# Expert-softmax reciprocals broadcast by DMA through HBM in place of TensorE transposes

### What does this kernel compute?

```python
def _moe_attn(x, Wq, Wk, Wv, Wo, Wsel_v, Wsel_o):
    q = _rope(jnp.einsum('bsd,hdp->bhsp', x, Wq))
    k = _rope(jnp.einsum('bsd,hdp->bhsp', x, Wk))
    gv = _gate(x, Wsel_v)
    v = jnp.einsum('bsd,bhse,hedp->bhsp', x, gv, Wv)
    att = jax.nn.softmax(jnp.einsum('bhsp,bhtp->bhst', q, k) / np.sqrt(P), axis=-1)
    o = jnp.einsum('bhst,bhtp->bhsp', att, v)
    go = _gate(x, Wsel_o)
    return jnp.einsum('bhsp,bhse,hepd->bsd', o, go, Wo)
...
x + _L0_attn_ref(xn, ...) + _L0_ffn_ref(xn, ...)   # the latter: _ln(src + _moe_attn(src)), then the feed-forward part
```

### What does the change do?

`R` and `RD` are gone, with the wide tile. `RECIP` writes the eight reciprocals of a partition to a tile of 32 columns, and VectorE transposes its 32x32 blocks. SyncE stores eight pieces of 4 partitions x 32 elements to HBM (`spread_rden`, after the second load of `go`), then issues the second load of `xx` and that of `gv`, waits for the eight stores, and loads the two heads' 512 reciprocals, each broadcast over 64 partitions, to the tile `scale` (`load_scale`). `ON` waits for these two loads and multiplies by `scale` instead of the PSUM bank.

```diff
@@ -31,10 +31,10 @@
 
 
 PRO, FIRST, INNER, LAST, TAIL = range(5)
-BEHIND = ("R", "AT", "AC", "ON", "U", "UH", "UL", "J", "YA")
+BEHIND = ("AT", "AC", "ON", "U", "UH", "UL", "J", "YA")
 AHEAD = ("P", "V", "QK", "ST", "QH", "QL", "SO", "RP", "RS", "PA", "PB", "VN", "SQ", "SK")
 
-PE_FILL = [[("R", 0), ("AT", 0), ("AC", 0)],
+PE_FILL = [[("AT", 0), ("AC", 0)],
            [("P", 0), ("P", 1), ("J", 0), ("P", 2), ("P", 3)],
            [("V", 0), ("J", 1), ("V", 1)],
            [("V", 2), ("J", 2), ("V", 3)],
@@ -65,7 +65,7 @@
              [("PA", 0), ("UL", 5), ("PB", 0)],
              [("UL", 6), ("SQ", 0)],
              [("UL", 7), ("VN", 0), ("SK", 0)],
-             [("RD", 0)]]
+             []]
 V_ORDER = [(0, 0), (0, 1), (1, 0), (1, 1), (0, 2), (0, 3), (1, 2), (1, 3)]
 
 
@@ -106,7 +106,7 @@
     out = []
     for s in range(SLOTS):
         for j in fill(kind, PE_FILL, s):
-            if (j[0] == "R" and bank == 0) or j == ("ST", bank):
+            if j == ("ST", bank):
                 out.append(j)
         if kind in (FIRST, INNER, LAST):
             out.append(("turn", s))
@@ -139,6 +139,7 @@
     go_d = nc.dram_tensor("go_d", (B, HP, 2, E, S), f32).ap()
     a_d = nc.dram_tensor("a_d", (B, HP, 2, CA, S), f32).ap()
     den_d = nc.dram_tensor("den_d", (B, HP, 2, S), f32).ap()
+    scale_d = nc.dram_tensor("scale_d", (2, TT, 4, 32), f32).ap()
     rden_d = nc.dram_tensor("rden_d", (B, H, S), f32).ap()
 
     with ExitStack() as ctx:
@@ -186,8 +187,9 @@
         va = sb("va", [NP, TT, 2, STRIP])
         nmax = sb("nmax", [NP, UNITS])
         den = sb("den", [NP, TT, 2])
-        rden = sb("rden", [NP, TT, 2])
-        rden_w = sb("rden_w", [NP, TT, 2, P])
+        rden = sb("rden", [NP, 32])
+        rden_t = sb("rden_t", [NP, 32])
+        scale = sb("scale", [NP, S])
         probs = sb("probs", [NP, 2, 2, S])
         pt_e = sb("pt_e", [NP, 2, TT, S])
         pt_c = sb("pt_c", [NP, 2, TT, S])
@@ -283,7 +285,9 @@
         v_ready = sem("v_ready")
         vc_ready = sem("vc_ready")
         rden_ready = sem("rden_ready")
-        rden_wide = sem("rden_wide")
+        rden_stored = sem("rden_stored")
+        scale_in = sem("scale_in")
+        on_done = sem("on_done")
         u_ready = sem("u_ready")
         uh_done = sem("uh_done")
         ul_done = sem("ul_done")
@@ -392,6 +396,21 @@
             def v_gated(kind, it):
                 at, prior, _ = w_at(kind, it, ("V", 7))
                 sp.wait_ge(w_free[at], prior + 1)
+
+            def spread_rden(it):
+
+                sp.wait_ge(rden_ready, 2 * it + 2)
+                for a in range(4):
+                    for j in range(2):
+                        sp.dma_start(scale_d[j, :, a, :], rden_t[a * 32 + j * TT:a * 32 + (j + 1) * TT, :]).then_inc(rden_stored, 16)
+
+            def load_scale(it, first):
+
+                sp.wait_ge(rden_stored, it * 128 + 128)
+                if not first:
+                    sp.wait_ge(on_done, it)
+                for j in range(2):
+                    sp.dma_start(scale[j * P:(j + 1) * P, :], scale_d[j].rearrange("t a c -> (t a c)").unsqueeze(0).to_broadcast([P, S])).then_inc(scale_in, 16)
 
             def body(p, b, kind, before=None, after=None, weights=False, more=False):
 
@@ -416,11 +435,13 @@
                 if before is not None:
                     sp.wait_ge(u_ready, it * E)
                 load_go(p, b, 1)
+                spread_rden(it)
                 if after is not None:
                     v_full(kind, it, 7)
                     load_x(after[1], 1)
                     v_gated(kind, it)
                     load_gv(*after)
+                load_scale(it, before is None)
 
             for half in range(2):
                 load_x(0, half)
@@ -567,12 +588,6 @@
                         of = it - 1 if kind != TAIL else it
                         pool.wait_ge(uh_done, of * E + e + 1)
                         nc.gpsimd.tensor_tensor(u_l[:, e % 2], uf[:, e % 2], u_h.bitcast(f32)[:, e % 2], ALU.subtract).then_inc(ul_done, 1)
-                    elif name == "RD":
-                        if kind != FIRST:
-                            pool.wait_ge(t_full[0], t_at(kind, it, 0, ("R", 0)) + 1)
-                        pool.wait_ge(rden_ready, it + 1)
-                        nc.gpsimd.tensor_tensor(rden_w[:].rearrange("q t j c -> q (t j) c"), rden[:].rearrange("q t j -> q (t j)").unsqueeze(2).to_broadcast([NP, TT * 2, P]),
-                                                zero_hb[:].rearrange("q (t c) -> q t c", c=P), ALU.add).then_inc(rden_wide, 1)
                     elif name == "RP":
                         proj_done()
                         cos = rope_sb[:, 0].unsqueeze(2).to_broadcast([NP, TT, 4, HALF])
@@ -785,14 +800,6 @@
                                                      stack[:, 2 * i + g, t].rearrange("q s c -> q (s c)"), ident_hb[:])
                     mm.then_inc(t_full[i], 1)
 
-                def turn_rden():
-
-                    o = t_bank(0, ("R", 0))
-                    pe.wait_ge(rden_wide, of + 1)
-                    for t in range(TT):
-                        mm = nc.tensor.transpose(o[:, t * NP:(t + 1) * NP], rden_w[:, t].rearrange("q j c -> q (j c)"), ident_sb[:])
-                    mm.then_inc(t_full[0], 1)
-
                 def turned_before(s):
 
                     for i in range(2):
@@ -847,8 +854,6 @@
                         turn_heads(i)
                     elif name == "ST":
                         turn_stack(i)
-                    elif name == "R":
-                        turn_rden()
                     elif name == "AT":
                         attend()
                     elif name == "AC":
@@ -904,7 +909,6 @@
                 pe.wait_ge(w_free[at], prior + 1)
             for i in range(2):
                 pe.wait_ge(t_free[i], t_at(LAST, PAIRS - 1, i, ("turn", 7)) + 1)
-            pe.wait_ge(t_free[0], t_at(TAIL, PAIRS - 1, 0, ("R", 0)) + 1)
 
             def c_bank(name, at):
                 if at > 0:
@@ -1105,6 +1109,7 @@
         @block.vector
         def _(dve):
             dve.wait_ge(consts_in, 7 * 16)
+            nc.vector.memset(rden[:], 0.0)
             dve.wait_ge(zeroed, 3)
             nc.vector.memset(primer[:, 2:3], 0.0).then_inc(y_free, 1)
             nb = 0
@@ -1221,16 +1226,17 @@
                         last.then_inc(free, 1)
                     elif name == "RECIP":
                         dve.wait_ge(exp_done, it * UNITS + 14)
+                        nc.vector.reciprocal(rden[:, 0:2 * TT].rearrange("q (j t) -> q j t", j=2), den[:].rearrange("q t j -> q j t")).then_inc(rden_ready, 1)
+                        dve.wait_ge(rden_ready, 2 * it + 1)
                         if kind != FIRST:
-                            dve.wait_ge(rden_wide, it)
-                        nc.vector.reciprocal(rden[:].rearrange("q t j -> q (t j)"), den[:].rearrange("q t j -> q (t j)")).then_inc(rden_ready, 1)
+                            dve.wait_ge(rden_stored, it * 128)
+                        nc.vector.transpose(rden_t[:], rden[:]).then_inc(rden_ready, 1)
                     elif name == "ON":
                         _, free, count = w_filled(("AT", 0))
                         dve.wait_ge(free, count)
-                        r = t_at(kind, it, 0, ("R", 0)) + 1
-                        dve.wait_ge(t_full[0], r)
-                        nc.vector.tensor_tensor(oo[:, 1], oo[:, 0], tbank[0][:], ALU.mult).then_inc(t_free[0], 1)
-                        dve.wait_ge(t_free[0], r)
+                        dve.wait_ge(scale_in, 32 * of + 32)
+                        nc.vector.tensor_tensor(oo[:, 1], oo[:, 0], scale[:], ALU.mult).then_inc(on_done, 1)
+                        dve.wait_ge(on_done, of + 1)
                     elif name == "U":
                         if i % 4 == 0:
                             dve.wait_ge(go_in[i // 4], 32 * of + 32)
```

### What does the profiler show before the change?

The page is one execution under the profiler, slowest core; times in us unless marked ns, Lnnn a source line. Parts: engine busy times, 40 slices in busy tenths (PEclk is TensorE's granted clock), DMA queues, the critical chain, the costliest instruction groups (busy, mean ns, idle before and its releaser), DMA issues.

```text
span 3510.8 us, 63063 instructions
## 1 busy us (share of the span) xinstructions
PE 3296.6 (94%) x18656; PEld 2453.1 (70%) x18656; DVE 2160.5 (62%) x3602; ACT 1841.1 (52%) x3906; POOL 1728.1 (49%) x1911
## 2 busy tenths in 40 slices
PE   2249999999999999999999999999999999998998
PEld 2237777777777777777777777777777777775765
DVE  6766666666666666666666666666666666664554
ACT  2225555555555556555555555555555555554121
POOL 2114456644664565554664466556545664552122
PEclk7669999999999999999999999999999999999999
DMA  3222233222322333223322332223222332223121
GB/s 100 83 78 63 73 83 87 70 65 74 87 74 72 74 89 86 68 65 88 86 65 66 90 85 74 68 71 93 74 68 63 89 86 73 74 62 90 48 72 48
DMA packets 88947, 265.57 MB, mean 76 GB/s; under 512 B 28240, under 2 KB 40784, under 8 KB 72272
## 3 DMA queue, kind: packets, MB, share of 16 engines
q1 hardware_dynamic: 88912, 265.15, 28.6%
HBM read 243.61 MB, written 21.50 MB: 76 GB/s over the span
## 4 chain that ended last, share of the span: by engine, by line
PE 93%; DVE 5%; issue 1%; ACT 1%; DMA 0%; POOL 0%; SPq 0%; POOLq 0%; DVEq 0%; ACTq 0%
PE bank L705 28%; PE bank L836 20%; PE bank L748 11%; PE bank L811 7%; PE bank L718 7%; PE bank L821 4%; PE bank L944 4%; PE bank L936 3%; PE bank L723 2%; PE bank L784 2%; PE bank L775 2%; PE bank L679 1%; PE bank L724 1%; PE bank L793 1%; DVE pt_e L1161 1%
## 5 line engine op out<-in xcount | busy, mean ns | idle before, releaser
L569 POOL TENSOR_TENSOR u_l<-uf,u_h 128x512 fp32r<-128x512 f32 x512 | 656.7, 1288 | 661.3 <-ACT u_h L1062 661.3
L1184 DVE TENSOR_REDUCE nmax<-bank 128x1 f32<-128x512 f32 (+3 forms) x1024 | 555.5, 584 | 399.1 <-PE bank L724 210.9
L705 PE MATMUL bank<-wv_h,xx 128*128 128x512 f32 x2048 | 743.3, 404 | 0.7 <-DVE q_l L1218 0.7
L1016 ACT ACTIVATE probs<-bank,nmax 128x512 f32<-128x512 f32 (+3 forms) x1024 | 590.7, 605 | 264.0 <-DVE nmax L1184 261.1
L1062 ACT ACTIVATE u_h<-uf 128x512 fp32r<-128x512 f32 x512 | 316.4, 629 | 531.2 <-DVE uf L1239 480.0
L1206 DVE TENSOR_TENSOR vm<-bank,gv 128x512 f32<-128x512 f32 x512 | 354.2, 692 | 346.7 <-PE bank L705 346.6
L705 PEld LDWEIGHTS bank<-wv_h,xx 128*128 128x128 f32 x2048 | 384.7, 188 | 125.5 <-issue 46.2
L748 PE MATMUL bank<-ident_sb,probs 128*128 128x128 f32 x3328 | 455.4, 274 | 0.9 <-ACT stackT L1050 0.9
L748 PEld LDWEIGHTS bank<-ident_sb,probs 128*128 128x128 f32 x3328 | 386.8, 141 | 64.2 <-issue 12.5
L1239 DVE TENSOR_TENSOR uf<-oo,go 128x512 f32<-128x512 f32 x512 | 414.8, 821 | 17.8 <-POOL u_l L569 8.5
L836 PE MATMUL bank<-u_h,wo_h 128*128 128x512 f32 x1024 | 414.8, 405 | 5.4 <-ACT u_h L1062 2.6
(11 more groups left out here) (141 smaller groups left out, 5010.7 us busy)
## 6 DMA issues: line engine op xcount, KB each, us to landing
go<-go_d SPq DMA_DIRECT2D x256, 512.0 KB, 6.1
xx<-xs_d SPq DMA_DIRECT2D x128, 512.0 KB, 3.3
pt_c<-in_x SPq DMA_DIRECT2D x16, 512.0 KB, 4.6
st<-in_wv SPq DMA_DIRECT2D x16, 512.0 KB, 6.9
xs_d<-xx SPq DMA_DIRECT2D x8, 1024.0 KB, 4.1
st<-in_wo SPq DMA_DIRECT2D x16, 512.0 KB, 7.3
a_d<-a_out SPq DMA_DIRECT2D x128, 32.0 KB
uf<-a_d SPq DMA_DIRECT2D x16, 256.0 KB
```

The lines of the kernel that those rows point to most:

```text
L569: nc.gpsimd.tensor_tensor(u_l[:, e % 2], uf[:, e % 2], u_h.bitcast(f32)[:, e % 2], ALU.subtract).then_inc(ul_done, 1)
L705: last = nc.tensor.matmul(out, lhs, rhs, start=n == 1, stop=n == 3 * len(chunks))
L1016: nc.scalar.activation(probs[:, s % 2, j, 0:w], sbank[j][:, 0:w], ACT.Exp, bias=nmax[:, 2 * s + j:2 * s + j + 1], **kw).then_inc(exp_done, 1)
L1184: nc.vector.tensor_reduce(nmax[:, 2 * s + j:2 * s + j + 1], sbank[j][:, 0:w], AX.X, ALU.max, negate=True).then_inc(nmax_ready, 1)
```

### What were the times without the change?

| | before |
|---|---|
| median of 3 runs | 3512.82 us (3512.2 to 3513.67) |
| profiled execution: time, span | 3512.62 us, 3510.8 us |
| busy over the span: TensorE, VectorE, ScalarE, GpSimd | 94%, 62%, 52%, 49% |
| chain that ended last: TensorE's share | 93% |
| TensorE busy in the stretch from 400 to 3200 us (main passes) | 2795.38 of 2800 us, granted clock 1.00 |
| DMA share, rate over that stretch | 0.30, 76 GB/s |
| L793, the four transposes of the reciprocals | 256 matmuls, 272/273/328 ns (min/median/max) |
| L574, GpSimd widening | 64 operations, median 1041 ns |
| L1232, VectorE `ON` | 64 operations, median 687 ns |

### What happened to the run time?

The edit hardly moved the run time (-0.38%).

The changed kernel takes 3499.82 us (median) against 3512.82 us: ratio 0.9962, 95% interval 0.9952 to 0.9973. It is faster by 13.0 us, where 34 us were forecast. One of the seven executions of the changed kernel took 14151.11 us at a granted clock of 0.687, for a reason that stays open, and is left out of the ratio; the other six took 3498.11 to 3501.20 us.

The account below looks back on a forecast made before the run. The prediction took TensorE to bound the main passes, busy for 2795.38 of 2800 us. Saving 0.56 x 64 = 36 us from 3512.8 gave 3477, with a few passes late 3479 us, range 3472 to 3505.

Parts of the forecast that it names:

- TensorE sets the time, so what leaves it leaves the time: Main passes: TensorE busy 2795.38 of 2800 us, other engines have room; work removed there saves its time, absent new waits.
- The saving of 0.56 us in each of 64 passes: Ahead of the attention: removing four transposes cuts 0.58 us to some 0.02 us of waiting, 36 us in all.
- Nothing else on TensorE's path moves: GpSimd widening goes and a small VectorE transpose comes, neither on TensorE's path; no size given.
- The trip through HBM fits, narrowly: Reciprocal to landed broadcasts: 9.6 us, plus up to 1 us of contention, within about 10.9 us.
- a budget of 10.9: From reciprocal to multiply: 9.9 us with TensorE sooner, plus 1.05 us spare in the chain behind the multiply.
- The strongest rival: Stores and broadcasts land 2 us over budget; first output matmul waits 2 us every pass; about 3605 us; slower: 0.11.

### Why was the prediction right in its sign and wrong in its size?

**The main cause.** The kernel became 13.0 us faster, not 34. The change took about 25 us from TensorE's stream, not 36, gave some 9 to 10 us back through the addresses of tiles that it didn't mean to touch, and lost 2.4 us to a wait in the closing pass. The new, wider tiles of the reciprocals push the tiles of the expert chain (`oo`, `uf`, `u_h`, `u_l`) and others up by 224 bytes in each partition, and with that the 512-column matmuls of most groups take 2 to 3 ns more each. Shown both ways: with the two small tiles moved behind all others, 32 unused bytes in their place, and nothing else changed, the changed kernel took 3491.05 us in place of 3499.82, a pass 45.95 in place of 46.11 us; the kernel before, with 224 unused bytes ahead of the same tiles, took 3519.91 us in place of 3512.73.

**TensorE sets the time, so what leaves it leaves the time: right.** TensorE was busy for 2795.38 of 2800 us before and 2789.49 after, and in the main passes nearly every group of matmuls ran without waiting for another engine.

**The saving of 0.56 us in each of 64 passes: the step that failed.** The distance from the first of the four transposes to the attention's first weight load was 0.58 us, and the forecast let only 0.02 us of it stay. But 0.17 us of it was a gap ahead of the attention, printed in its row as a wait for a ScalarE copy. With the transposes gone the same gap of 0.17 us stands there, marked "issue", and the distance from the mask matmul is 0.22 us. So 0.36 us went at this place; with its neighbours it was 0.38 us in each pass at equal addresses (46.33 us before, 45.95 in the changed kernel with the old addresses), which is 23.7 us in 62 passes and 0.9 us in the last. With the transposes alone taken out of the kernel before, the time fell by 19.7 us; there the first output matmuls came 0.64 us late in 7 passes, which hid 4.5 us more.

**Nothing else on TensorE's path moves: wrong.** The forecast's sum had no term for where tiles lie. That term was 62 x 0.16 = 10 us by the traces and 8.8 us by the medians. A reader of the diff could have seen the cause, 32 bytes becoming 128 + 128 in the middle of the allocation, but nothing in the trace before gave its price.

**The trip through HBM fits, narrowly: right.** The forecast set 9.6 us from the reciprocal to the landed values, up to 1 more with contention, against a budget of 10.9. It took 9.0 us, 1.1 us ahead of the multiply, which waited for ScalarE. That the sum is close is in part luck, as its terms missed both ways: the eight stores took 2.62 us to issue (2.4 forecast) and the two broadcast loads 4.3 us from first issue to last landing (3.8 forecast), while the last store landed in 1.16 us (2.8 forecast) and SyncE, busy with two other loads, needed 1.47 us to come to the broadcasts. The strongest rival, transfers so slow that the output matmuls wait 2 us in each pass, did not come. Its sum was wrong as well: with 0.5 us for each issue and 3.5 us for each landing the terms add up to 12.6 us and not 12.9, so 1.7 us over the budget, 109 us in 64 passes, and a time of about 3586 us, not 3605. Ten transfers of this kind added to the kernel before left it at 3512.76 us.

**The last pass: not foreseen.** It has no next pair's work between reciprocal and multiply, so the trip through HBM shows, and the trip is longer: the stores, issued right behind two 512 KB loads, landed 3.9 us after the last one's issue in place of 1.16. TensorE waited for 4.98 us, 2.60 before. Without the transfers the stretch from the last attention to the output matmuls behind it is 8.50 us as before, with them 10.88. That costs 2.4 us.

**The sum with these sizes:** -23.7 - 0.9 + 10.0 + 2.4, and 0.8 from the stretches ahead and behind, is -11.4 us, the difference of the profiled spans (3510.8 and 3499.4); the medians differ by 13.0.

**What stays open.** Which two accesses collide isn't shown. The groups of values slow down too (1.378 to 1.397 us for six), although their own operands, `wv_h`, `wv_l` and `xx`, keep their addresses; so it isn't only TensorE's own reads of `u_h` and `u_l`. Moving only `oo`, `uf`, `u_h`, `u_l` and `a_out` sufficed (3523.08 us against 3512.90), so the readers and writers of these tiles are suspects. The trace of that run points to both kinds of reader. The matmuls of the values slow down above all while VectorE, ScalarE or GpSimd works on the moved tiles: between 400 and 3140 us they start 229.3 ns apart before and 231.4 shifted, and 230.6 and 230.9 ns while none does. The output matmuls, which read moved tiles themselves, slow down while none does too, from 232.0 to 233.9 ns. That is a comparison of two traces, and no run took one of these readers away. Only one distance, 224 bytes, was tried.

### What carries over to other kernels?

- Price work that leaves a full engine by what the distance between its neighbours will be without it, not by the whole distance; a short gap at its end, whatever its label, may belong to the neighbour and stay. Here it was 0.17 of 0.58 us.
- A change that adds or widens a small tile moves every tile behind it. In a kernel bound by TensorE, try it with new tiles behind the others, or hold the old addresses with a filler, before judging the change; here that was worth 8.8 of 21.9 us.
- The trip through HBM was free for the full TensorE where 10 us of other work lay over it, and showed where the pipeline drained, 2.4 us. Look at the last pass by itself: other work is missing there, and the order of transfers is another.

### What did the runs show of the hardware?

- The pitch of TensorE's matmuls, the distance from one start to the next, depends on where tiles lie in SBUF. Six 512-column matmuls of the output experts took 1.388 us (231 ns each), and 1.402 us (234 ns each) with other tiles 224 bytes higher, at a granted clock of 1.00, the 2.4 GHz level, in both. The Trainium skill, "TensorE: Matmul & The Clock Gate", section "Back-to-back issue gap", puts a 512-column matmul at about 131 ns in a stream of weight loads and matmuls, and at about 216 ns (N / 2.4 + 2.5) by itself at the full clock. The traces here, which are such a stream of float32r matmuls, show more than either, and a part that moves with addresses alone.
- VectorE's multiply of 128 x 512 took 687 ns with one operand in PSUM and a median of 1107 ns (691 to 1568) with both in SBUF. In the passes of the changed kernel GpSimd runs beside it:

```profile
1541.96 1.16 POOL L581 TENSOR_TENSOR v_sb<-v_next,zero_hb 128x512 f32<-128x512 f32 x1 [11.86 <-PE bank L818]
...
1542.57 1.11 DVE L1238 TENSOR_TENSOR oo<-oo,scale 128x512 f32<-128x512 f32 x1 [3.84 <-ACT oo L1058]
```

  In the closing pass, where GpSimd is idle, the same instruction took 0.69 us. Over the 64 multiplies of the changed kernel the time goes with the overlap: 691 ns beside none of GpSimd's work, 1015 ns beside 0.47 us of it, 1568 ns beside 1.02 us. With one operand in PSUM, in the kernel before, it stayed at 686 to 689 ns beside 0.56 us. The Trainium skill says in "VectorE: DVE Perf Modes", section "Two Vector instructions with no wait between them", that the second SBUF operand is read through an interface shared with GpSimd; the trace agrees, 1.11 against 0.69 us for two SBUF operands with GpSimd at work and without. It cost no time here, as the chain behind had 1.04 us to spare.
